# Differences of planes: from pool, in SBUF, to the vector engine, out of PSUM

## The edit

ScalarE copies planes 0 and 1 alone. VectorE reads planes 2 and 3 of the same set from the bank, subtracts planes 0 and 1 in `X`, and writes the differences into `X`, for all eight groups. TensorE takes the bank for a new set when VectorE has read it. The odd sets of group 6 use `p_t` too. VectorE has the first two subtractions of step `g` ahead of a scaling of group `g + 1`, and the third and the fourth each behind the statistics of one tile of group `g + 4`; pool's subtractions are gone. Beside this (not shown) the four semaphores of the weight's loads are shared by the two ffn phases, and the name of a helper is changed.

```diff
@@ -158,6 +158,18 @@
     Xp = None if X is None else X[:].rearrange("p k (s m) -> p k s m", s=4)
     p_t, p_n, p_r, p_o, p_s, p_m = banks
 
+    def normed_bank(g, c):
+
+        return p_t if isinstance(g, int) and g >= NG - 2 and c % 2 else p_n
+
+    def normed_planes(g, c):
+
+        return normed_bank(g, c)[:].rearrange("p (k s m) -> p k s m", k=4, s=4)
+
+    def plane_part(g, c, planes):
+
+        return Xp[:, c % 2 * 4:c % 2 * 4 + 4, planes, bass.ds(g * (FTOK // 4) + (c // 2 * 32 + 1), 32)]
+
     def scale_bank(g, k):
 
         if first_round(g):
@@ -247,13 +259,6 @@
             wait(pool, x_normed, g)
             pool.wait_ge(ln_var, g + 1)
             pool.tensor_tensor(rstd[:], vpe[:], minus_half[:], ALU.pow).then_inc(ln_rstd, 1)
-
-        def differences(g):
-
-            quads = bass.ds(g * (FTOK // 4) + 1, FTOK // 4)
-            pool.wait_ge(n_copied, 4 * g + 5)
-            for to, of in ((2, 0), (3, 1)):
-                pool.tensor_tensor(Xp[:, :, to, quads], Xp[:, :, to, quads], Xp[:, :, of, quads], ALU.subtract)
 
         def body(g, p):
             if first_round(g):
@@ -270,8 +275,6 @@
                 pool.wait_ge(res_biased, 4 * g + q + 1)
                 pool.wait_ge(m_scaled, 4 * g + q + 1)
                 pool.tensor_tensor(y[:, p, t, h], y[:, p, t, h], res[:, t, h], ALU.add).then_inc(y_done, 1)
-                if q == 3 and X is not None and exists(g - 1) and not late(g):
-                    differences(g - 1)
                 if q == 0 and X is not None and late(g):
                     conv.outer_sum(pool, 0)
                     conv.outer_sum(pool, 1)
@@ -429,12 +432,11 @@
             dve.tensor_scalar(res[:, t, :], y[:, (NG - 1) % 2, t, :], nmv[:, t, 0:1], nrstd[:, t:t + 1],
                               ALU.subtract, ALU.mult).then_inc(y_normed, 1)
 
-        def differences(copied, first, count):
-
-            quads = slice(first + 1, first + 1 + count)
-            dve.wait_ge(n_copied, copied + 1)
-            for to, of in ((2, 0), (3, 1)):
-                dve.tensor_tensor(Xp[:, :, to, quads], Xp[:, :, to, quads], Xp[:, :, of, quads], ALU.subtract)
+        def difference(g, c):
+
+            dve.wait_ge(n_copied, 4 * g + c + 2)
+            dve.tensor_tensor(plane_part(g, c, slice(2, 4)), normed_planes(g, c)[:, :, 2:4, :], plane_part(g, c, slice(0, 2)),
+                              ALU.subtract).then_inc(n_differenced, 1)
 
         def body(g, p):
             for q in range(4):
@@ -444,6 +446,10 @@
                     scale(g + 1, 1 - p, 2 * q)
                     if q:
                         low(g + 1, 1 - p, 2 * q - 1)
+                if q == 3 and X is not None and exists(g - 1):
+                    difference(g - 1, 0)
+                    difference(g - 1, 1)
+                if exists(g + 1):
                     scale(g + 1, 1 - p, 2 * q + 1)
                     low(g + 1, 1 - p, 2 * q)
                 if q == 0 and exists(g + 3):
@@ -454,8 +460,14 @@
                     out_normalise(g - 1, 1 - p)
                 if q == 3 and exists(g + 1):
                     low(g + 1, 1 - p, KD - 1)
-                if q == 3 and exists(g + 4):
-                    stats(g + 4, p)
+                if q == 3:
+                    for t in range(FT):
+                        if exists(g + 4):
+                            tile_stats(g + 4, p, t)
+                        if X is not None and exists(g - 1):
+                            difference(g - 1, 2 + t)
+                    if exists(g + 4):
+                        mean_var(g + 4)
                 if q == 2 and X is not None and late(g):
                     dve.wait_ge(scaled, 8 * NG)
                     for i in range(RING):
@@ -504,16 +516,13 @@
             act.copy(a_hi[p][:, k, :], scale_bank(g, k)[:, FTOK:HALF]).then_inc(hi_done, 1)
 
         def sign_w(k):
-            act.wait_ge(w_loaded[k // 2], 16)
+            act.wait_ge(w_loaded[k // 2], 16 + 16 * turn)
             act.activation(wsign[:, k, :], w_raw[:, k, :], ACT.Sign).then_inc(w_signed, 1)
 
         def copy_normed(g, c):
 
             act.wait_ge(n_full, 4 * g + c + 2)
-            k0 = c % 2 * 4
-            bank = p_t if late(g) and c % 2 else p_n
-            quads = bass.ds(g * (FTOK // 4) + (c // 2 * 32 + 1), 32)
-            act.copy(Xp[:, k0:k0 + 4, :, quads], bank[:].rearrange("p (k s m) -> p k s m", k=4, s=4)).then_inc(n_copied, 1)
+            act.copy(plane_part(g, c, slice(0, 2)), normed_planes(g, c)[:, :, 0:2, :]).then_inc(n_copied, 1)
 
         def body(g, p):
             for q in range(4):
@@ -625,10 +634,11 @@
         def normed(g, p, c):
 
             pe.wait_ge(y_normed, g + 2 + (late(g) and c // 2))
-            wait(pe, n_copied, 4 * g + c + 1 - (late(g) and c > 0))
-            if late(g):
+            two = isinstance(g, int) and (g == NG - 1 or g == NG - 2 and c > 0)
+            wait(pe, n_differenced, 4 * g + c - two)
+            if two:
                 pe.wait_ge(t_copied, 4 * NG)
-            bank = p_t if late(g) and c % 2 else p_n
+            bank = normed_bank(g, c)
             for j in range(4):
                 k = c % 2 * 4 + j
                 normalised = res[:, c // 2, :] if late(g) else y[:, p, c // 2, :]
@@ -748,11 +758,12 @@
                 f.softmax(1)
                 f.stats(3, 1)
                 group_loop(dve, f.body)
+                for c in range(2):
+                    f.difference(NG - 1, c)
                 f.last_stats(1)
                 f.last_normalise(1)
-                f.differences(4 * (NG - 1), (NG - 2) * (FTOK // 4), FTOK // 4)
-                for t in range(FT):
-                    f.differences(4 * (NG - 1) + 2 * t + 2, (NG - 1) * (FTOK // 4) + t * (P // 4), P // 4)
+                for c in range(2, 4):
+                    f.difference(NG - 1, c)
 
             @block.scalar
             def _(act):
```

More of the change, by code:

```diff
@@ L72, in exists @@
     return not isinstance(g, int) or 0 <= g < NG
-SET_UP = ("first_loaded", "gate_loaded", "bias_loaded", "scales_loaded", "rows_zeroed", "adder_scales", "bias_halved", "w_signed")
+SET_UP = ("first_loaded", "gate_loaded", "bias_loaded", "scales_loaded", "rows_zeroed", "adder_scales", "bias_halved", "w_signed",
+          "w_loaded0", "w_loaded1", "w_loaded2", "w_loaded3")
 Phase = namedtuple("Phase", "sync pool vector scalar tensor")
@@ L81 @@
 VectorSteps = namedtuple("VectorSteps", "start constants tile_stats mean_var stats normalise_tile normalise round_scales part_scales "
-                                        "softmax scale low last_stats last_normalise differences body")
+                                        "softmax scale low last_stats last_normalise difference body")
 ScalarSteps = namedtuple("ScalarSteps", "copy_t sign_w copy_logits exponent copy_routing high copy_normed body")
@@ L96, in sem @@
         return sems.enter_context(nc.semaphore(f"{tag}_{name}"))
-    first_loaded, gate_loaded, bias_loaded, scales_loaded, rows_zeroed, adder_scales, bias_halved, w_signed = set_up
+    first_loaded, gate_loaded, bias_loaded, scales_loaded, rows_zeroed, adder_scales, bias_halved, w_signed, *w_loaded = set_up
     x_loaded = [sem(f"x_loaded{p}") for p in range(2)]
-    w_loaded = [sem(f"w_loaded{s}") for s in range(4)]
     consts = sem("consts")
@@ L114, in feed_forward @@
         n_stats, n_mean, n_var, n_rstd, y_normed = (sem(n) for n in ("n_stats", "n_mean", "n_var", "n_rstd", "y_normed"))
-        n_full, n_copied = sem("n_full"), sem("n_copied")
+        n_full, n_copied, n_differenced = sem("n_full"), sem("n_copied"), sem("n_differenced")
     srcv = src.rearrange("(g t p) d -> g p t d", p=P, t=FT)
@@ L478, in vector @@
                            softmax, scale, low, None if X is None else last_stats, None if X is None else last_normalise,
-                           None if X is None else differences, body)
+                           None if X is None else difference, body)
     def scalar(act):
```

## The program it belongs to

```python
x = x + 0.5 * ffn(layernorm(x))        # signs of the weights, scales by a softmax over 8 experts
x = x + attention(layernorm(x))        # begins with conv_general_dilated, 3 taps, over the tokens
x = x + 0.5 * ffn(layernorm(x))

# ffn, xf of 2048 x 1024:
routing = softmax(xf @ gate_w.T)
out = xf * (routing @ in_channel_scale) @ sign(weight).T * (routing @ out_channel_scale) + bias
```

## Where the time went without the edit

| | before |
|---|---|
| time, median of three runs (lowest to highest) | 1028.48 us (1027.41 to 1028.79) |
| the profiled execution: its own time | 1030.44 us |
| the profiled execution: its span | 1028.3 us |
| mean granted clock of TensorE over the span | 0.967 of full speed |
| TensorE busy (matmul) | 922.7 us, 90% |
| VectorE busy | 707.2 us, 69% |
| ScalarE busy | 427.4 us, 42% |
| pool busy | 372.2 us, 36% |

### Its profile

How to read it: one execution, slowest core, us unless ns; L and a number is a source line. 1 busy time by engine, 2 the same in 40 slices (tenths; PEclk the granted TensorE clock), 3 DMA queues, 4 the chain that set the end, 5 groups by cost and what they waited for, 6 DMA issues and landing times.

```text
span 1028.3 us, 15188 instructions
## 1 busy us (share of the span) xinstructions
PE 922.7 (90%) x4960; PEld 700.5 (68%) x4960; DVE 707.2 (69%) x1469; ACT 427.4 (42%) x1127; POOL 372.2 (36%) x317
## 2 busy tenths in 40 slices
PE   3789999895999999999988998998899788999997
PEld 2466677673333677788767786777777666787786
DVE  5677776568898898655685488189459857667552
ACT  3534444331134326243664355255535544343331
POOL 2145555573543321000223142133133441554555
PEclk8899999997999999999989999999999899999999
DMA  9433322322333341684003022212152484333332
GB/s 283 157 123 123 124 83 82 144 82 73 109 107 124 132 148 68 225 293 177 2 11 92 9 75 83 62 41 71 51 142 75 165 251 138 123 123 145 122 121 106
DMA packets 43011, 119.97 MB, mean 117 GB/s; under 512 B 7232, under 2 KB 16448, under 8 KB 41536
## 3 DMA queue, kind: packets, MB, share of 16 engines
q1 hardware_dynamic: 42944, 119.11, 35.2%
HBM read 87.64 MB, written 31.46 MB: 116 GB/s over the span
## 4 chain that ended last, share of the span: by engine, by line
PE 51%; DVE 15%; issue 5%; ACT 3%; DMA 1%; POOL 0%; POOLq 0%; DVEq 0%; ACTq 0%; SPq 0%
PE a_p_g L1791 17%; PE a_p_g L619 11%; PE c_p_m L1237 4%; PE c_p_m L1239 3%; PE c_p_m L1241 3%; PE c_p_m L1240 3%; PE a_p_s L1815 2%; DVE a_sums L1691 2%; DVE a_s L1688 2%; PE a_p_o L1839 2%; ACT a_s L1587 1%; PE a_p_s L562 1%; PE a_p_t L1825 1%; DVE a_pt L1705 1%; DMA c_raw<-in_conv_w_dram 1%
## 5 line engine op out<-in xcount | busy, mean ns | idle before, releaser
L1520 POOL TENSOR_TENSOR a_s<-a_s,a_sums 128x512 f32<-128x512 f32 x64 | 66.7, 1042 | 281.0 <-DVE a_sums L1697 281.0
L272 POOL TENSOR_TENSOR f_y<-f_y,f_res 128x512 f32<-128x512 f32 x64 | 82.9, 1296 | 143.9 <-DVE f_y L474 143.4
L1587 ACT ACTIVATE a_s<-a_s,a_nmx 128x128 f32<-128x128 f32 x256 | 99.4, 390 | 42.4 <-DVE a_nmx L1693 42.4
L619 PE MATMUL f_p_m<-f_wsign,f_a_hi 128*128 128x512 f32 x256 | 106.2, 415 | 0.0
L1791 PE MATMUL a_p_g<-c_xs_hi,x_room 128*128 128x512 f32 x256 | 96.8, 426 | 9.7 <-DVE c_xs_lo L1653 9.0
L619 PE MATMUL a_p_g<-f_wsign,f_a_hi 128*128 128x512 f32 x256 | 103.4, 404 | 0.0
L619 PE MATMUL f_p_m<-f_wsign,f_a_lo 128*128 128x512 f32 x256 | 102.5, 400 | 0.0
L619 PE MATMUL a_p_g<-f_wsign,f_a_lo 128*128 128x512 f32 x256 | 101.1, 395 | 0.0
L1237 PE MATMUL c_p_m<-c_vf,c_ring_f 128*128 128x512 f32 x192 | 86.3, 606 | 9.5 <-DVE c_ring_f L902 6.8
L269 POOL TENSOR_TENSOR f_res<-f_res,f_hbias 128x512 f32<-128x512 f32 x64 | 84.2, 1315 | 8.4 <-DMA f_res<-x_after_attention 7.2
L1239 PE MATMUL c_p_m<-c_vh,c_ring 128*128 128x512 f32 x192 | 75.4, 393 | 5.1 <-issue 2.9
(11 more groups left out here) (219 smaller groups left out, 2177.4 us busy)
## 6 DMA issues: line engine op xcount, KB each, us to landing
c_raw<-in_conv_w_dram SPq DMA_DIRECT2D x24, 768.0 KB, 4.3
f_w_raw<-in_w_t_dram SPq DMA_DIRECT2D x8, 1024.0 KB, 11.8
f_res<-in_x_dram SPq DMA_DIRECT2D x16, 512.0 KB, 4.5
x_after_ffn<-f_y SPq DMA_DIRECT2D x8, 1024.0 KB, 6.3
f_xin<-x_after_attention SPq DMA_DIRECT2D x8, 1024.0 KB, 5.1
f_res<-x_after_attention SPq DMA_DIRECT2D x16, 512.0 KB, 4.5
out_dram<-f_y SPq DMA_DIRECT2D x8, 1024.0 KB, 6.3
f_xin<-in_x_dram SPq DMA_DIRECT2D x7, 1024.0 KB, 5.1
```

Source lines behind the costliest of these rows:

```text
L272: pool.tensor_tensor(y[:, p, t, h], y[:, p, t, h], res[:, t, h], ALU.add).then_inc(y_done, 1)
L619: last = pe.matmul(p_m[:, q % 2, :], part[p][:, k, q // 2 * P:q // 2 * P + P], wsign[:, k, q % 2 * HALF:q % 2 * HALF + HALF], start=(k == ...
L1520: pool.tensor_tensor(s[:, r], s[:, r], sums[:, r].unsqueeze(2).broadcast_to([P, 4, P]), ALU.mult).then_inc(probs_ready, 1)
L1587: done = act.activation(s[:, r, h, :], s[:, r, h, :], ACT.Exp, bias=nmx[:, r, h:h + 1], scale=SCALE, accum_out=sums[:, r, h:h + 1])
```

## Expected

It took TensorE to run nearly without a gap, waiting for VectorE, one queue in program order. Losses 3.6 + 1.2 + 3.4 = 8.2 us gave 1036.5 us, 8 times in 10 between 1031 and 1040.5.

## Timing with the edit

The kernel now needs 0.74% more time.

| | before | with the change |
|---|---|---|
| time, median of 15 runs each (lowest to highest) | 1025.21 us (1019.50 to 1030.88) | 1033.52 us (1029.18 to 1037.02) |
| ratio, 95% interval | | 1.0074 (1.0058 to 1.0090) |
| the profiled execution: its own time | 1030.44 us | 1034.38 us |
| the profiled execution: its span | 1028.3 us | 1032.5 us |

The change makes the kernel slower by 0.0074 x 1025.21 = 7.6 us (5.9 to 9.2). The busy times of the page say nothing of it: the engine that lost work (pool, 372.2 to 356.5 us) and the one that gained some (VectorE, 707.2 to 713.4 us) are both far from full.

A forecast was written before the change was run, and what follows sets the result against it.

The forecast's parts named there:

- Last step: Last group: first subtraction behind filters and a scaling, TensorE stalls about 3.2 us, statistics start late; 3.4 us lost.
- Steps 1 to 3: Groups 1 to 3: third subtraction behind one tile's statistics delays the fourth transposes 1.2 us each; 3.6 us lost.
- Steps 4 to 6: Groups 4 to 6, without statistics there: copy, then subtraction costs some 0.4 us each, together 1.2 us.
- Two earlier subtractions and a shorter last copy: Behind the last group's delayed statistics: these about cancel, so they add nothing to the sum.
- Pool's subtractions: Twelve, after pool's last addition of a group, where TensorE does not wait for them; removing them buys little.
- the faster case: Subtractions fit VectorE's gaps: 0.38 us before second sets (six groups) and normalisation's 1.8 us vanish; near 1024.5 us, chance 0.04.

## Afterwards

### Why the prediction was right in the sum and not in every step

The largest single cause of the 7.6 us (5.9 to 9.2) by which the kernel became slower is the last step of the loop. There the first subtraction stands behind three filters and a scaling in VectorE's queue; TensorE stands still for 3.08 us until it is done, and all that follows is late. Step 7 took 26.65 us instead of 21.72, and with its first two subtractions put between the filters 22.40 us; the kernel then took 1.0030 of the old time (1.0004 to 1.0057) instead of 1.0074. With the change kept for the last two groups alone, which is the last step and what stands behind it, and pool's work kept everywhere else, steps 1 to 6 took what they had before and the kernel 3.2 us (1.0 to 5.3) more. The rest lies in steps 1 to 3 and 4 to 6; in the one pair of profiles, whose parts add up to more than the 7.6 us, it is 2.87 and 1.41 us.

Point by point, as the prediction had it (8.2 us in all on 1028.48, which is 1036.7 and was put down as 1036.5 us; measured 1033.52, against 1025.21 for the kernel before in the same 15 runs):

- *Last step, 3.4 us by a stall of TensorE of 3.2 us.* The stall was 3.08 us, and where TensorE kept its clock the step was 3.3 us longer than before (24.99 and 25.01 against 21.72). Left out was the clock: in three of the five profiles with this stall, TensorE came out of it at 1.2 GHz, and the step was 4.7 to 4.9 us longer.
- *Steps 1 to 3, 3.6 us, because TensorE waits 1.2 us for the bank before the fourth set "and the rest of the group follows".* This is the step that failed. The wait was there, 1.20 us, but with the third subtraction put ahead of the statistics it vanished and the three steps took 79.27 us, against 79.17. The rest did not follow because the scaling of the quarter, the event that both engines lead to, stands in VectorE's queue behind the statistics: before the change TensorE's product ended 0.94 us ahead of it (117.00 against 117.94 us in step 2). The 2.87 us that these steps lost came over VectorE's queue: in step 2, 0.68 us by two subtractions in a stretch in which it has no gap, and 0.22 us by which that stretch starts later (the remaining 0.09 us of this step lie outside its last quarter). About as much, 0.23 us, was added to TensorE's wait before the second set (0.61 instead of 0.38 us); that this is the reason is read off the trace and not isolated. With the fourth subtraction moved into a wait of VectorE, 0.22 to 0.24 us of a step came back. The size, 3.6 for 2.87 us, was near by luck: of the two engines that lead to the scaling, the prediction named the one whose wait was easy to see.
- *Steps 4 to 6, 0.4 us each by copy and then subtraction.* Measured 0.48, 0.40 and 0.53 us. With a second bank for steps 5 and 6 the waits went, and step 5 took 22.39 us, 1.4 less than with the change. The Trainium skill's page Perfetto Trace Analysis, section Optimizing Tensor Performance, advises to rotate independent groups of matmuls through different PSUM banks, so that the emptying of one overlaps the next; the trace agrees, with 1.4 us a step.
- *Two earlier subtractions and a shorter last copy about cancel behind the loop.* From step 7's last scaling to the convolution it took 9.00 us in the profile of the change and 9.04 to 9.40 in the five other profiles with this code there, against 9.10 before.
- *Pool's subtractions stood where nobody waits for them, so dropping them buys little.* With them put back for groups 0 to 5, steps 1 to 6 were within 0.03 us of before; pool's 15.7 us of busy time appear nowhere as a gain. The wait of the normalisation for pool that the faster case counted on was not there in the loop at all: between 62 and 262 us its group has 0.0 us of idle time before it, in both kernels. And the wait before the second set, which the faster case had vanish, grew.

One rival for steps 1 to 3 is an accident between pool and VectorE that makes a step up to 1.0 us longer (last section). It is not this loss, since it was there before as well: in steps 1 to 3 VectorE's normalisation of two tiles took 2.17, 2.50 and 2.51 us before, and 2.17, 2.58 and 2.60 us with the change.

### What to carry to other kernels

When work moves to an engine with gaps, its price is set by where it stands in that engine's queue and by what is held until it is done, and its duration alone does not tell it: here a subtraction of 0.33 us at the end of a queue kept TensorE waiting for 3.08 us, while two of them in a stretch without a gap cost their own 0.68 us. A wait that a trace shows is a cause only if the end moves when it is taken away; where two engines reach the same event with little slack, change the order on one and see. And where two engines now empty a bank one after the other, a second bank that stands free is worth trying: here it gave back 1.4 us a step.

### What the runs showed of the hardware

A step of the loop can take 1.0 us more or less with the same code, and it goes with 0.1 us of timing. VectorE normalises two tiles of a group (L331) just when pool adds the bias (L274) as soon as its data has landed. First with the change, step 2, the timelines of VectorE and of pool:

```profile
97.88 2.58 DVE L331 TENSOR_SCALAR f_xin<-f_xin,f_mv,f_rstd 128x1024 f32<-128x1024 f32 x2
...
98.61 1.29 POOL L274 TENSOR_TENSOR f_res<-f_res,f_hbias 128x512 f32<-128x512 f32 x1 [1.08 <-DMA f_res<-in_x_dram]
```

and in the kernel that has the first two subtractions of step 7 between the filters, where step 2 is untouched:

```profile
96.53 1.53 DVE L331 TENSOR_SCALAR f_xin<-f_xin,f_mv,f_rstd 128x1024 f32<-128x1024 f32 x2
...
97.33 1.88 POOL L274 TENSOR_TENSOR f_res<-f_res,f_hbias 128x512 f32<-128x512 f32 x1 [1.14 <-DMA f_res<-in_x_dram]
```

Where pool starts 0.73 us after VectorE, it takes its usual 1.29 us and VectorE 2.58; where it starts 0.80 us after, VectorE takes 1.53 us and pool 1.88. One of the two waits for the other, and the step is 26.52 or 25.52 us long. The Trainium skill's page SBUF — State Buffer, section Who interferes with whom, says that pool and VectorE in its two-port modes share a pair of ports as an exclusive lock, and that whoever issues first keeps it for the whole instruction; both cases here agree with it, 1.05 us against 0.59 us.

TensorE's clock had two answers to the same stall: after some 3.1 us of standing still it was granted 0.50 (1.2 GHz) in three profiles and stayed at 1.00 (2.4 GHz) in two. Another dip, in step 6, cost 1.57 us: the step took 24.23 us with it in the profile of the change, and 22.66 us without it in that of the kernel with two subtractions between the filters, which leaves step 6 as it is. Differences of one or two microseconds between single profiles of this kernel are therefore to be read by steps whose clock and whose normalisation are alike.
